# First attention of a two-layer block: two heads as row tiles, paired maxima, one plan for both batches, padding and masking on GpSimd

**Trace summary.** The page is one execution under the profiler, slowest core; times in us unless marked ns, Lnnn a source line. Parts: engine busy times, 40 slices in busy tenths (PEclk is TensorE's granted clock), DMA queues, the critical chain, the costliest instruction groups (busy, mean ns, idle before and its releaser), DMA issues.

```text
span 1801.7 us, 24850 instructions
## 1 busy us (share of the span) xinstructions
PE 1600.4 (89%) x7926; PEld 1172.7 (65%) x7926; DVE 1071.0 (59%) x2260; ACT 815.7 (45%) x1664; POOL 146.2 (8%) x143
## 2 busy tenths in 40 slices
PE   3339999789997999999599989989999998999998
PEld 3335555555554888788476666667666676887887
DVE  8967666266654444444777768658776766333333
ACT  5422666326665333333255545555555554333332
POOL 3220000100000000000211111111111110000000
PEclk9566999859999999999799999999999999999999
DMA  6440000000001200000100000000000004000000
GB/s 212 154 190 1 1 1 1 2 1 1 1 1 39 103 1 1 0 0 0 27 1 1 1 1 1 0 1 0 0 0 1 1 0 187 1 13 12 0 12 12
DMA packets 19949, 44.21 MB, mean 25 GB/s; under 512 B 7552, under 2 KB 17408, under 8 KB 18304
## 3 DMA queue, kind: packets, MB, share of 16 engines
q1 hardware_dynamic: 19840, 42.96, 6.4%
HBM read 27.23 MB, written 15.73 MB: 24 GB/s over the span
## 4 chain that ended last, share of the span: by engine, by line
PE 50%; issue 33%; DVE 8%; POOL 5%; ACT 2%; DMA 0%; POOLq 0%; DVEq 0%; ACTq 0%; SPq 0%
PE ps L1189 11%; PE ps L1191 10%; PE ps L1190 10%; PE ps L1252 5%; PE ps L1268 4%; PE ps L1281 4%; POOL prb L501 4%; PE ps L1136 2%; DVE nmax L873 2%; PE ps L1230 1%; POOL vd L506 1%; PE ps L1255 1%; ACT qTa L570 1%; DVE deq L798 1%; PE ps L1271 1%
## 5 line engine op out<-in xcount | busy, mean ns | idle before, releaser
L873 DVE TENSOR_REDUCE nmax<-ps 128x1 f32<-128x512 f32 (+3 forms) x304 | 192.7, 660 | 106.0 <-PE ps L1255 73.3
L943 DVE TENSOR_TENSOR prod<-gel,ps 128x512 f32<-128x512 f32 x128 | 88.0, 687 | 217.5 <-PE ps L1191 216.0
L579 ACT ACTIVATE prob<-ps 128x1024 f32<-128x1024 f32 (+1 forms) x192 | 152.1, 812 | 100.0 <-PE ps L1271 72.1
L512 ACT ACTIVATE inh<-prod 128x512 fp32r<-128x512 f32 x128 | 80.9, 632 | 214.9 <-DVE prod L943 214.9
L1252 PE MATMUL ps<-kTa,qTa 128*128 128x512 f32 (+3 forms) x384 | 164.0, 475 | 9.0 <-DVE nmax L873 5.7
L677 ACT ACTIVATE prb<-ps,nmb,rqk 128x128 f32<-128x128 f32 x256 | 113.8, 456 | 118.5 <-DVE nmb L1087 118.5
L610 ACT ACTIVATE gel<-ps 128x512 f32<-128x512 f32 x128 | 76.4, 597 | 152.9 <-PE ps L1191 152.8
L946 DVE TENSOR_TENSOR inl<-prod,inh 128x512 fp32r<-128x512 f32 x128 | 89.2, 697 | 89.4 <-ACT inh L512 89.4
L1450 PE MATMUL ps<-kTb,qTb 128*128 128x256 f32 x512 | 135.2, 402 | 0.0
L1268 PE MATMUL ps<-qTa,kTa 128*128 128x512 f32 (+3 forms) x384 | 130.5, 415 | 4.6 <-ACT prob L579 4.6
L1422 PE MATMUL ps<-wTb,oT 128*128 128x256 f32 x528 | 128.1, 386 | 0.7 <-ACT oT L512 0.7
(11 more groups left out here) (207 smaller groups left out, 3440.4 us busy)
## 6 DMA issues: line engine op xcount, KB each, us to landing
wb_keep<-wTs SPq DMA_DIRECT2D x1, 5120.0 KB, 19.5
wTb<-wb_keep SPq DMA_DIRECT2D x1, 5120.0 KB, 17.7
wqr<-L_attn_b_wq SPq DMA_DIRECT2D x1, 2048.0 KB, 11.6
wor<-L_attn_b_wo SPq DMA_DIRECT2D x1, 2048.0 KB, 14.6
X<-L_attn_a_x SPq DMA_DIRECT2D x1, 2048.0 KB, 10.8
wd_keep<-wdl SPq DMA_DIRECT2D x1, 2048.0 KB, 6.3
wd_keep<-wdh SPq DMA_DIRECT2D x1, 2048.0 KB, 10.8
wlow_keep<-wgl SPq DMA_DIRECT2D x1, 2048.0 KB, 15.2
```

Source lines behind the costliest of these rows:

```text
L579: act.activation(prob[:, step % 2, 2 * v:2 * v + 2, 0:w], ps[:, 3 + 2 * v:5 + 2 * v, 0:w], ACT.Exp)\
L873: dve.tensor_reduce(nmax[:, i, half, h0:h0 + nh], ps[:, 1 + n % 2, 0:nh * w].rearrange("p (h k) -> p h k", h=nh), AX.X, ALU.max, negate=Tr ...
```

**Timings so far.**

| | before |
|---|---|
| time, median of 3 (us) | 1805.62 (1801.14 to 1806.6) |
| the profiled execution: its time, its span (us) | 1803.48, 1801.7 |
| granted TensorE clock, mean of the span | 0.937 |
| PE, PEld busy (us) | 1600.4, 1172.7 |
| DVE, ACT, POOL busy (us) | 1071.0, 815.7, 146.2 |
| PE busy in the first four slices of 45 us (tenths) | 3, 3, 3, 9 |
| second batch of the first attention: first transposes at (us) | 347.52 |
| last quad's transposes back at, the feed-forward block's first matmul at (us) | 566.72, 583.56 |

**Reference program.**

```python
def _L0_attn_a_ref(x, Wq, Wk, Wv, Wo, bo):
    ...
    q = (x @ Wq).reshape(Bsz, Tlen, H, D)
    k = x @ Wk
    v = x @ Wv
    scores = jnp.einsum('bihd,bjd->bhij', q, k) / jnp.sqrt(jnp.float32(D))
    ...
    causal = j <= i
    scores = jnp.where(causal, scores, -jnp.inf)
    attn = jax.nn.softmax(scores, axis=-1)
    out = jnp.einsum('bhij,bjd->bihd', attn, v).reshape(Bsz, Tlen, C)
    return out @ Wo + bo
...
    x = x + _L0_attn_a_ref(_layernorm(x, axis=-1), ...)
    x = x + _L0_ffn_ref(_layernorm(x, axis=-1), ...)
    x = x + _L0_attn_b_ref(_layernorm(x, axis=-1), ...)
    x = x + _L0_ffn_ref(_layernorm(x, axis=-1), ...)
```

**Change tried.** Head elements are padded to 64 rows instead of 128 (the high query twice, the low query, two rows for the maximum), so two heads lie in the two halves of the 128 rows. A maxima item computes two heads by two matmuls on the row halves into two banks, with the causal mask put into the bank first, and one VectorE operation reduces both banks. An S item is one head on its row half in one of three banks, and ScalarE takes the exponential of one head at a time. On the diagonal GpSimd zeroes the probabilities of two heads by affine_select, where a matmul had added a mask; it also writes the query padding. The maximum is written into the padded queries themselves, and R transposes these again. One list-scheduled plan holds both batches, with the projections and outputs in it (kinds G to K, A, Y), and all kinds in X_KINDS alternate between two pairs of banks. The low half of the down weights is reloaded whole, in four quarters, once the attention is done.

```diff
+MAXES = [(0, 0, 0, 2), (1, 0, 0, 2), (2, 0, 0, 1), (2, 0, 1, 1), (3, 0, 0, 1), (3, 0, 1, 1)]
+MAXES += [(4, 0, 0, 1), (4, 0, 1, 1), (4, 1, 0, 2), (5, 0, 0, 1), (5, 0, 1, 1), (5, 1, 0, 2)]
+MAXES += [(i, half, p, 1) for i in (6, 7) for half in range(2) for p in range(2)]
...
+        if kind == "S":
+            w = step_width(n // 4)
+            return ([("R", u, chunk_of(n // 4)), heads[-3] if len(heads) > 2 else None],
+                    (0.45 * w + 10) * (1, 0.4)[n % 2], [("ACT", act(w))])
...
+        if kind == "V":
+            w = step_width(n)
+            return [("S", u, 4 * n + 3), copies[-1] if n in (0, CT) and copies else None], 1.7 * w + 80, []
...
+    streams = [ss, xs, rest]
+    while any(streams):
+        options = []
+        for k, st in enumerate(streams):
+            t = begin(st[0]) if st else None
+            if t is not None:
+                readers = needs(st[0])[2]
+                options.append((max(t, free["PE"]), free[readers[0][0]] if readers else 0, k))
+        place(streams[min(options)[2]].pop(0))
     return plan
...
+X_KINDS = "NJKTRMOAY"
...
-        qpad = sb("qpad", [P, TB, 4, P], F32R, mid)
-        qTa = sb("qTa", [P, 2, 4, T], F32R, mid)
...
+        qpad = [sb("qpad_even", [P, TB, 4, 64], F32R, mid), qpad_odd]
+        qTa = sb("qTa", [P, 2, 2, T], F32R, mid)
+        kTa = sb("kTa", [P, B, T], F32R, mid)
...
+            for q in range(4):
+                w = NT // 4 * E
+                sp.dma_start(wdl[:, q * NT // 4:(q + 1) * NT // 4, :].rearrange("p a b -> p (a b)").bitcast(F32),
+                             wd_keep[:, NT * E + q * w:NT * E + (q + 1) * w]).then_inc(sem(f"wdl_back{q}"), 16)
...
+            def pad(u, a):
+                b, q = divmod(u, QUADS)
+                tt = slice(a * CT, (a + 1) * CT)
+                src = qkv[:, b, tt, q * 64:(q + 1) * 64].rearrange("p t (h d) -> p t h d", h=4)
+                qp = qpad[u % 2][:, tt, :, :]
+                pool.tensor_copy(qp[:, :, :, 0:DA], src).then_inc(sem("q_high"), 1)
+                pool.tensor_copy(qp[:, :, :, DA:2 * DA], src)
+                zeros(qp[:, :, :, 48:50], 2)
+                pool.wait_ge(sem("q_high"), count("P", u, a))
+                pool.tensor_tensor(qp[:, :, :, 32:48], src, qp[:, :, :, 0:DA].bitcast(F32), ALU.subtract).then_inc(sem("q_pad"), 1)
...
+                elif (u, n) in DIAGONAL_PAIRS and kind == "S":
+                    step, h = divmod(n, 4)
+                    buf = (count("V", u, step) - 1) % 2
+                    pool.wait_ge(sem("exp"), count("S", u, n))
+                    pr = prob[:, buf, h - 1:h + 1, 0:P]
+                    pool.affine_select(out=pr, in_=pr, compare_op=ALU.is_ge, fill=0.0, base=0,
+                                       pattern=[[0, 2], [1, P]], channel_multiplier=-1).then_inc(sem("past_only"), 1)
...
-                    elif kind == "S":
...
-                        act.activation(prob[:, step % 2, 2 * v:2 * v + 2, 0:w], ps[:, 3 + 2 * v:5 + 2 * v, 0:w], ACT.Exp)\
-                           .then_inc(sem("exp"), 1)
...
+                elif kind in "TR":
+                    act.wait_ge(sem("q_tp"), count(kind, u, n))
+                    copy(qTa[:, u % 2, :, n * C:(n + 1) * C], ps[:, bank:bank + 2, :], "q_ready")
+                elif kind == "S":
+                    step, h = divmod(n, 4)
+                    w = step_width(step)
+                    k, v = count("S", u, n), count("V", u, step)
+                    act.wait_ge(sem("sT_mm"), k)
+                    if h == 0 and v > 2:
+                        act.wait_ge(sem("pv"), v - 2)
+                    act.activation(prob[:, (v - 1) % 2, h, 0:w], ps[:, 4 + k % 3, 0:w], ACT.Exp).then_inc(sem("exp"), 1)
...
+                    dve.wait_ge(sem("s_mm"), count("M", u, n))
+                    dve.tensor_reduce(nmax[:, u % 2, i, half, 2 * p0:2 * (p0 + np_)].rearrange("p (k b) -> p b k", b=2),
+                                      ps[:, bank:bank + 2, 0:np_ * w].rearrange("p b (k w) -> p b k w", w=w),
+                                      AX.X, ALU.max, negate=True).then_inc(sem("maxed"), 1)
...
-                        for h in range(h0, h0 + nh):
-                            bk = ps[:, 1 + n % 2, (h - h0) * w:(h - h0 + 1) * w]
-                            diag = half * C + w == (i + 1) * P
-                            last = pe.matmul(bk, qTa[:, q % 2, h, i * P:(i + 1) * P], kTa[:, half * C:half * C + w],
-                                             start=True, stop=True)
-                            if diag:
-                                last = pe.matmul(bk[:, w - P:w], identb[:, :], causal[:, :],
-                                                 start=False, stop=True, skip_group_check=True)
-                        last.then_inc(sem("s_mm"), 1)
...
-                        for h in range(2):
-                            bk = ps[:, 3 + 2 * v + h, 0:C - w0]
-                            last = pe.matmul(bk, kTa[:, j * P:(j + 1) * P], qTa[:, q % 2, 2 * v + h, cc * C + w0:(cc + 1) * C],
-                                             start=True, stop=True)
-                            if j >= CT * cc:
-                                last = pe.matmul(bk[:, 0:P], identb[:, :], causalT[:, :], start=False, stop=True,
-                                                 skip_group_check=True)
-                        last.then_inc(sem("sT_mm"), 1)
...
+                elif kind == "M":
+                    i, half, p0, np_ = MAXES[n]
+                    w = max_width(n)
+                    pe.wait_ge(sem("k_ready"), count("K", b, half))
+                    pe.wait_ge(sem("q_ready"), count("T", u, i // CT))
+                    diag = half * C + w == (i + 1) * P
+                    if diag:
+                        for hh in range(2):
+                            o = ps[:, bank + hh, 0:np_ * w].rearrange("p (k w) -> p k w", w=w)[:, :, w - P:]
+                            pe.matmul(o, identb[:, :],
+                                      causal[:, :].rearrange("p (a k) -> p a k", a=1).broadcast_to([P, np_, P]),
+                                      start=True, stop=False, skip_group_check=True)
+                    for p in range(p0, p0 + np_):
+                        for hh in range(2):
+                            rows = slice(64 * hh, 64 * hh + 64)
+                            last = pe.matmul(ps[:, bank + hh, (p - p0) * w:(p - p0 + 1) * w],
+                                             qTa[rows, u % 2, p, i * P:(i + 1) * P], kTa[rows, b, half * C:half * C + w],
+                                             start=not diag, stop=True, skip_group_check=True)
+                    last.then_inc(sem("s_mm"), 1)
+                    released[bank // 2] = ("maxed", count("M", u, n))
+                elif kind == "S":
+                    step, h = divmod(n, 4)
+                    cc, j = (0, step) if step < CT else (1, step - CT)
+                    w0 = C - step_width(step)
+                    k = count("S", u, n)
+                    pe.wait_ge(sem("q_ready"), count("R", u, cc))
+                    if k > 3:
+                        pe.wait_ge(sem("exp"), k - 3)
+                    rows = slice(64 * (h % 2), 64 * (h % 2) + 64)
+                    pe.matmul(ps[:, 4 + k % 3, 0:C - w0], kTa[rows, b, j * P:(j + 1) * P],
+                              qTa[rows, u % 2, h // 2, cc * C + w0:(cc + 1) * C], start=True, stop=True)\
+                      .then_inc(sem("sT_mm"), 1)
+                elif kind == "V":
+                    cc, j = (0, n) if n < CT else (1, n - CT)
+                    w0 = C - step_width(n)
+                    pe.wait_ge(sem("exp"), count("S", u, 4 * n + 3))
+                    if on_diagonal(n):
+                        pe.wait_ge(sem("past_only"), DIAGONAL_PAIRS[u, 4 * n + 3])
+                    if j == 0 and count("C", u, cc) > 1:
+                        pe.wait_ge(sem("o_ready"), count("C", u, cc) - 1)
+                    for h in range(4):
+                        last = pe.matmul(ps[32 * h:32 * h + 32, 7, w0:C], vpad[:, b, j, :],
+                                         prob[:, (count("V", u, n) - 1) % 2, h, 0:C - w0], start=j == 0, stop=j >= CT * cc,
+                                         skip_group_check=True)
+                    last.then_inc(sem("pv"), 1)
```

**Estimate beforehand.** The prediction took TensorE to bound the kernel before. Eight quads of 34 us (272), a fill of about 35 and a tail of 15 make 322 against 447 us, 125 less: 1680 us, range 1640 to 1740.

**Effect.** New time over old: 0.9435, so faster.

| | before | after |
|---|---|---|
| time, median (us) | 1803.78 (4 runs) | 1702.56 (1697.06 to 1705.68, 4 runs) |
| ratio to before | 1 | 0.9435, interval 0.9401 to 0.9469 |
| span of the profiled execution (us) | 1801.7 | 1695.3 |
| mean granted TensorE clock | 0.937 | 0.952 |

A forecast was written before the change was run, and what follows sets the result against it.

The forecast's parts named there:

- A quad of 34 us: First attention, four heads: 34 us after the change, in-order waits included, against about 43 us before.
- nearly level: Per quad after the change: TensorE 28 us, ScalarE 29, VectorE some 25, so no single one saves the whole difference.
- waits in order: Engines waiting in order within a quad; the forecast took 34 us a quad for them, over engine times of 25 to 29.
- the scaling of TensorE's work: TensorE per quad: modelled durations scaled as before, 43 of 68, giving 28 us of TensorE.
- the sum of modelled durations: A quad's matmuls on TensorE: modelled durations added up fall from about 68 to 44 us, by estimate.
- The maxima, put at half: Maxima matmuls of two heads paired on row halves, estimated at half their modelled durations.
- The scores, put at 0.7 of their cost: Scores matmuls paired on row halves, estimated at 0.7 of their modelled durations.
- Masks dropped: TensorE in each quad: 32 mask matmuls dropped, 232 ns each.
- The rival: First attention: low clock like 0.59 throughout, no row-half overlap, quad about 50 us, kernel 1830 us; slower given 0.03.
- Fill and ends: First attention: one fill of about 35 us and a tail of 15 beside eight quads, 322 us in all.

**Why the prediction was right, and which terms were off.**

The main cause. The stage, the first attention, is shorter by two parts of about equal size. With the batches put apart again and all else as in the changed kernel, the time was 1754.6 us: 52 us of the 101 come from the one plan over both batches, which spares the second batch its fill and drain (as the batches were apart, TensorE was busy for 8.4 of 23.9 us between them, and in the next fill the granted clock was 0.50 for 26 us on end). The other 50 us are what the rest of the change gives, the row halves, the paired maxima and the masks on GpSimd: 32 of them lie in the four quads between the fills and the last quads, which take 34.1 to 36.2 us each where they took 42.9 to 43.7. What one plan would give to the kernel before, with its old quads, no run shows.

**A quad of 34 us.** Forecast 34, measured 34.1 to 34.6 in four of the six quads in the middle. That it came so near is partly luck, as two terms were off in opposite ways. The forecast took 28 us of TensorE, "nearly level" with 29 of ScalarE and 25 of VectorE, and some 5 us for waits in order. In fact TensorE is still what sets the quad: busy for 32.8 of 34.1 us, against 24.9 of ScalarE and 23.6 of VectorE. The step that missed is the scaling of TensorE's work. What the forecast called the sum of modelled durations, 68 us falling to 44, is near the busy times of the kinds of matmuls added up over a quad, which fell from 65 to 40 us (the durations themselves add up to 114 and 102). So that fall came about as forecast, but TensorE's own busy time did not follow in proportion: it went from 43.1 to 32.8 us. The maxima, put at half, did fall from 13.2 to 6.2 us of time to the next matmul. The scores, put at 0.7 of their cost, kept 11.3 of 12.0 us. That each thing in TensorE's order counts is shown by three runs: the maxima on one row half made the quad 36.4 us, all maxima and scores on one half 39.2, the scores' masks back on TensorE 41.8.

**Masks dropped.** The forecast listed them as one of several savings. To bring them back costs more within the quad than any other thing tried, and for a reason that the forecast did not have: with the masks back on TensorE the kernel took 1769.9 us, two thirds of the gain gone, at 240 ns a mask. In the kernel before, the same 32 masks took only 2.3 us of a quad, 73 ns each to the next matmul. A mask matmul over the whole array between matmuls on row halves held the next one back by 0.16 us, where it was 0.04 between matmuls over the whole array. By the Trainium skill, TensorEngine Tiling (Array Packing), section Tiling Modes, a change of tiling mode drains TensorE; the trace agrees in these 0.12 us more. So the row halves and the masks on GpSimd belong together: their values don't simply add.

**Row halves overlap, at full clock.** The rival, a stage at the low clock without overlap and slower than before, did not come: the six quads in the middle ran at 1.00, and the overlap gave 5.1 us a quad. With the overlap taken away from all maxima and scores, the fill's low clock lasted longer: the second part of the first quad ran at 0.50 for 49 us, with TensorE busy all the time, where it ran at 1.00 in the changed kernel; the profiled execution took 1774 us, of which some 22 are the clock, by an estimate from the same part of later quads.

**Fill and ends, 22 us too little.** From 135 us on, the stage was forecast at 322 us and took 344. The forecast counted from the slice in which TensorE gets busy, but tokens were being projected from 111 us before (106 after). From 135 us the first quad ends at 216, so the fill beside a quad is 47 us and not 35. What the forecast's fill lacked is the second batch's preparation, which the one plan puts there: with the batches apart, the first quad ended at 199.8 us, after 330 matmuls from 135 us on instead of 395. The change of batch, which the sum did not have, makes one quad 45.3 us instead of 34.1, with 327 matmuls instead of 257; 45 of them are of the first batch's output projection. A last 2 us are in the quad before the turned order of the last one. With these 12, 11 and 2 us, less 5 for a shorter last quad and end, the sum is 342, near the measured 344. Moving 8.6 us of the second batch's statistics out of the fill's way did not mend it: the first exponential came 7.3 us earlier, TensorE then waited 11.4 us for the normalised tokens, and the time stayed at 1705.3 us. Whether the second batch's preparation would cost less beside later quads is open.

**What to carry to other kernels.**

Cut a staged loop's time at a mark that recurs, such as the copy that ends each tile, before pricing its instructions: what a loop pays once per pass (fill, drain, a clock that has fallen) was worth as much here as a fifth off its steady step, and one plan over all passes got most of it. If matmuls go to row halves of the array, move full-array helpers such as mask matmuls out of their midst in the same change. Where busy times look level, ask of the waits which engine the others wait for: its order sets the step.

**What the runs showed of the hardware beyond the forecast.**

GpSimd beside VectorE. In the timeline after, four small VectorE operations take 0.49 us together when alone, and 4.19 us when they start while GpSimd adds the bias:

```profile
123.99 0.49 DVE L971 TENSOR_SCALAR kpad<-qkv 128x64 fp32r<-128x64 f32 x4
```

```profile
132.64 4.54 POOL L634 TENSOR_TENSOR X<-X,bob 128x2048 f32<-128x2048 f32 x1
...
133.93 4.19 DVE L971 TENSOR_SCALAR kpad<-qkv 128x64 fp32r<-128x64 f32 x4
```

The first of them took 3304 ns, where the median is 186, and ended as the addition did, at 137.2 us. By the Trainium skill, GPSIMD Engine Reference, section Key points, the two engines share their SBUF interfaces, and VectorE instructions in a two-port mode or with two SBUF inputs contend. The trace agrees that they collide here; in which mode VectorE was, no run shows. The maxima, which read PSUM, were not slowed by GpSimd's masks: 1219 ns with them, and 1220 ns where TensorE did the masks.
